# Sparse graph attention on one core: x loads and row stores on ScalarE's queue, six more adjacency tiles in phase 1

## The chip, the cores and the metric

The kernel runs on one core of one Trainium2 chip. The metric is the time of one execution on the device in microseconds (us). Three runs of the kernel before gave 538.22, 538.60 and 539.98 us, median 538.6. The profiled execution took 537.92 us, of which its trace covers a span of 536.1.

## The reference

N = 4096 nodes with D = 256 features, H = 8 heads of 64. The adjacency matrix is dense in memory (4096 x 4096 float32, 64 MB) but has about two ones in a row. All is float32.

```
adj  = maximum(adj, eye(N))
K, Q, V = x Wk[h], x Wq[h], x Wv[h]               # per head, 256 -> 64
att  = softmax(Q K^T / 8 - 1e16 (1 - adj))        # per head
y    = x + sum over heads of (att V) Wo[h]
out  = layernorm(y)                               # over the 256 features, no scale or shift
```

## The kernel before

The kernel gathers only the keys and values that a row's ones name. T = 32 tiles of 128 rows each, in two phases. Engines are PE (TensorE), DVE (VectorE), ACT (ScalarE), POOL (GpSimd) and SP (the queue for plain DMAs); each runs its instructions in order, and semaphores connect them.

**Phase 1** has 32 steps n. Step n loads 128 rows of x (`load_x`, 128 KB), transposes them on PE (`turn_x`), copies them on ACT (`copy_x`), multiplies by the key and value weights (`project`: 8 matmuls of 128x512), copies the two halves out of PSUM on ACT (`copy_kv`) into one of four places of the tile `row`, and stores them in the table `kv_table` in DRAM (`store`, 512 KB). On PE the order is `turn_x(n+1)`, `project(n)`, then perhaps a pack.

Between the steps adjacency tiles (2 MB each, `load_adj`) are scanned: `itself(t)` on DVE sets the diagonal, `pack(t)` on PE turns the tile's ones into numbers in PSUM (8 bf16 matmuls and a small one, counted by `adj_used`), `largest(t)` on DVE finds them, and every fourth tile `decode` turns them into lists of columns. `scans(n)` says which tiles step n scans: t = 0 to 19, three in four steps at first and two in five at the end (EARLY = 20). Tiles 20 to 23 (up to FIRST_LATE = 24) are scanned between the phases, and tiles 24 to 31 in the first eight steps of phase 2 (`late_tile`). There are 8 buffers for adjacency tiles: 0 and 1 in `adj_sb`, 2 to 7 in the arena, where the gathered rows of phase 2 will lie. Before, tiles from 20 on go to buffers 0 and 1 alone.

The 4096 rows are sorted by how many ones they have, in two groups of 16 tiles: `count_degrees`, `places`, `find_places` give each row its rank, POOL writes the lists to `order_table` in that order (`write_order`, 16 indirect DMAs a group) and reads them back (`read_order`), and `lists` on DVE turns them into indices (`near_ok`). Group 0 is sorted in phase 1, group 1 in phase 2.

**Phase 2** has 32 steps over sorted tiles, in the order ORDER, with CAP[t] neighbours (1 to 12, 114 in all). For each, POOL gathers 128 rows of x (`fetch_x`, up to 8 ahead: RING), and CAP[t] times 128 rows of `kv_table` into slots of the arena (`fetch`, 512 KB each; `rooms` gives each tile its slots and the tile whose `pv_ps` must be counted before), and last stores the result (`give`, 7 steps late). PE transposes x and makes the queries, DVE multiplies and sums (`score`, line 977), softens and weighs (line 1023), PE sums the weighted rows transposed (`accumulate`, line 596) and projects (line 608), ACT norms.

What sets the order around the change: SP's queue is written out by hand: in step n x of step n+4, the store of step n-1, then the adjacency tiles whose buffer step n-1 freed; the weights for phase 2 stand at n = 12. POOL begins phase 2 only when 20 tiles are scanned and all 32 stores have landed, since the gathered x lie in `row`.

Of the kernel before, what the change touches and what calls it, by code (L numbers as in the profile page):

```python
# [6 lines left out]
def graph_attention_resnorm_kernel(nc, x, adj, wks, wqs, wvs, wo, out):  # L7
# [8 lines left out]
    P = 128  # L16
# [29 lines left out]

    ORDER = [15, 12, 7, 13, 3, 10, 2, 9, 11, 0, 14, 5, 4, 8, 1, 6] + [GT + i for i in (2, 11, 12, 8, 4, 3, 10, 13, 1, 0, 5, 6, 14, 9, 7, 15)]
    CAP = [CAPS[i % GT] for i in ORDER]
    SLOTS = 25

    def rooms():

        user = [-1] * SLOTS
        plan = []
        for t, c in enumerate(CAP):
            a = min(range(SLOTS - c + 1), key=lambda a: (max(user[a:a + c]), a))
            plan.append((a, max(user[a:a + c]) + 1))
# [8 lines left out]
    EARLY = 20
    BETWEEN = 4
    FIRST_LATE = EARLY + BETWEEN
    BUFFERS = 8
    BUFFER = [t % BUFFERS if t < EARLY else t % 2 for t in range(T)]  # L70
    USES = [BUFFER[:t + 1].count(BUFFER[t]) for t in range(T)]
    LAST_USE = [max([e for e in range(t) if BUFFER[e] == BUFFER[t]], default=-1) for t in range(T)]
    BATCH = 4
    BATCHES = [(a, min(BATCH, T - a)) for a in range(0, T, BATCH)]
    STEPS = 4 + 4 * LEVELS + 1 + 3 * BATCH + 3
# [1 line left out]
    RING = 8  # L77
# [15 lines left out]
    with ctx:  # L93
# [18 lines left out]
        wo_sb = sb("wo_sb", [P, HC, D])  # L112
        eps = sb("eps", [P, 1])

        adj_sb = sb("adj_sb", [P, 2, 2, HALF])
        row = sb("row", [P, SIDES, 2 * HK + D])
        xT = sb("xT", [P, 2, DC, P])
        arena = sb("arena", [P, SLOTS, 2 * HK])

        keys = sb("keys", [P, BATCH, SEGS * 8], i32)  # L120
        col = sb("col", [P, BATCH, SEGS * 8], i32)
# [21 lines left out]

        spent = row[:].rearrange("p b c -> p (b c)")
        prod = spent[:, 0:PIECE * HK].rearrange("p (a c) -> p a c", c=HK)
        xq = spent[:, PIECE * HK:PIECE * HK + RING * D].rearrange("p (u d) -> p u d", d=D)
        lg = sb("lg", [P, SIDES, CAPS[0], H])
        pr = sb("pr", [P, SIDES, CAPS[0], H])
        mx = sb("mx", [P, SIDES, H])
# [9 lines left out]
        square = sb("square", [P, D])  # L159
        shift = sb("shift", [P, SIDES, 1])  # L160

        logits = adj_sb[:, 0, :, :].rearrange("p h m -> p (h m)")
        kT = adj_sb[0:KD, 1, :, :].rearrange("p h m -> p (h m)")
        spare = arena[:].rearrange("p a c -> p (a c)")
        taken = [0]

        def carve(shape):
# [154 lines left out]
        def adj_buffer(t):  # L322

            b = BUFFER[t]
            if b < 2:
                return adj_sb[:, b, :, :].rearrange("p h m -> p (h m)")
            return spare[:, (b - 2) * N:(b - 1) * N]

        def scans(n):
# [6 lines left out]

        @block.sync
        def _(sp):
            def load_x(n):

                if n >= 4:
                    sp.wait_ge(xT_ps, n - 3)
                sp.dma_start(row[:, n % 4, 2 * HK:], x_v[n, :, :]).then_inc(x_in[n % 4], 16)

            def store(n):

                sp.wait_ge(kv_copied, n * 2 + 2)
                sp.dma_start(kv_v[n, :, :], row[:, n % 4, 0:2 * HK]).then_inc(rows_out[n % 4], 16)
# [6 lines left out]
            load_x(0)
            for j, (wsrc, landed) in enumerate(((wks, wk_in), (wvs, wv_in))):
                for c in range(DC):
                    sp.dma_start(w[:, c, j * HK:(j + 1) * HK].rearrange("p (h k) -> p h k", h=H),
                                 wsrc[:, c * P:(c + 1) * P, :].rearrange("h p k -> p h k")).then_inc(landed, 16)
            for n in range(1, 4):  # L360
                load_x(n)
            load_adj(0)
            sp.wait_ge(column_ok, 2)
            sp.dma_start(column[1:2, :], column_lo[0:1, :]).then_inc(column_in, 16)
            for t in range(1, 4):
                load_adj(t)
            for n in range(T):
                if n + 4 < T:
                    load_x(n + 4)
                if 4 <= n + 4 < BUFFERS:  # L370
                    load_adj(n + 4)
                if n:
                    store(n - 1)
                    for t in range(BUFFERS, T):
                        if LAST_USE[t] in scans(n - 1):
                            load_adj(t)
                if n == WEIGHTS_AT:
                    for c in range(DC):
                        sp.dma_start(w[:, c, 2 * HK:].rearrange("p (h k) -> p h k", h=H),
                                     wqs[:, c * P:(c + 1) * P, :].rearrange("h p k -> p h k")).then_inc(wq_in, 16)  # L380
                    sp.dma_start(wo_sb[:], wo.rearrange("h k o -> (h k) o").rearrange("(c p) o -> p c o", p=P)).then_inc(wo_in, 16)
            store(T - 1)
            for t in range(BUFFERS, T):
                if LAST_USE[t] >= EARLY or LAST_USE[t] in scans(T - 1):
                    load_adj(t)
# [25 lines left out]
        def _(pool):  # L411
# [33 lines left out]
            write_order(0)  # L445
            read_order(0)
            pool.wait_ge(arena_zero, 1)
            pool.wait_ge(adj_used, EARLY)
            for b in range(4):
                pool.wait_ge(rows_out[b], 16 * (T // 4))  # L450

            def fetch_x(t):

                place = ORDER[t]
                pool.wait_ge(near_ok, t // GT + 1)
                if t >= RING:
                    pool.wait_ge(y_ps, t - RING + 1)
                nc.gpsimd.indirect_dma_start(xq[:, t % RING, :], None, x[:, :],  # L458
                                             bass.IndirectOffsetOnAxis(ap=near[:, place, 0:1], axis=0)).then_inc(xq_in[t % RING], 16)

            def fetch(t):

                place = ORDER[t]
                if ROOM[t][1]:
                    pool.wait_ge(pv_ps, ROOM[t][1])
                for a in range(CAP[t]):

                    nc.gpsimd.indirect_dma_start(gathered(t)[:, a, :], None, kv[:, :],  # L468
                                                 bass.IndirectOffsetOnAxis(ap=near[:, place, 1 + a:2 + a], axis=0),
                                                 bounds_check=N - 1, oob_is_err=False).then_inc(kv_in[t % RING], 16)  # L470
# [11 lines left out]
                return GT - 1 if t < GT - 1 and last >= GT else last  # L482

            asked = 0
            for t in range(X_AHEAD):
                fetch_x(t)
                asked += 1
            for t in range(T + LAG):
                if t < T:
                    fetch(t)  # L490
                while asked <= ahead(t):
                    fetch_x(asked)
                    asked += 1
# [11 lines left out]
        def _(pe):  # L505
# [18 lines left out]
            def turn_x(n):  # L524

                pe.wait_ge(x_in[n % 4], (n // 4 + 1) * 16)
                if n >= 2:
                    pe.wait_ge(xT_ok, n - 1)
                for c in range(DC):
                    last = nc.tensor.transpose(banks[XT + n % 2][:, c * P:(c + 1) * P],  # L530
                                               row[:, n % 4, 2 * HK + c * P:2 * HK + (c + 1) * P], ident[:])
                last.then_inc(xT_ps, 1)

            def project(n):
# [33 lines left out]
            def turned(t):  # L568

                pe.wait_ge(xq_in[t % RING], (t // RING + 1) * 16)  # L570
                for c in range(DC):
                    last = nc.tensor.transpose(banks[XQ_PS][:, c * P:(c + 1) * P], xq[:, t % RING, c * P:(c + 1) * P], ident[:])  # L572
                last.then_inc(xqT_ps, 1)

            def query(t):
# [25 lines left out]
            def project_sum(t):  # L601

                if t:
                    pe.wait_ge(joined, t)
                nc.tensor.matmul(banks[Y_PS][:, 0:D], ident[:], xq[:, t % RING, :], start=True, stop=False)
# [94 lines left out]
        def _(act):  # L700
            nc.scalar.preload_act_table_set("natural_log_exp_and_others")

            def copy_x(n):

                act.wait_ge(xT_ps, n + 1)
# [5 lines left out]
            def copy_kv(n):  # L711
# [406 lines left out]
```

## Time and profile before

| | |
|---|---|
| Median of three runs | 538.6 us |
| Profiled execution | 537.92 us, span 536.1 us |
| Granted clock of PE, mean | 0.882 of full speed |
| Busy | PE 412.1 us (77%), DVE 317.1 (59%), POOL 233.9 (44%), ACT 163.4 (30%) |
| DMA | 150.44 MB, mean 281 GB/s |
| DMA queues | 90.19 MB on the hardware queue (q1, SP), 59.90 MB on the software queue (q0, POOL) |

The page cuts the span in 40 slices of 13.4 us. Digits are the busy share in tenths:

```profile
PE   4866599998997996759969923957979695379970
DVE  1113302424143034189979999889896865999940
ACT  2211122222222321001523510524536352123770
POOL 2000000000004602773507777878777777758420
PEclk9979789998998999679989975978989897769996
DMA  8999999989946836999999640687778786646400
```

How to read it: phase 1 fills slices 1 to 16, phase 2 begins in slice 18. The DMA engines are full in slices 1 to 11, then again in slices 17 to 22; POOL's digit 7 or 8 is an engine that issues without a pause, since issuing gaps don't count as busy. In phase 2 the busy share of DVE is highest.

### The profile page before, as it was taken

The numbers are of one execution on the slowest core, as the hardware profiler recorded it, in microseconds if no ns is written. First come the engines' busy times: TensorE is split into PE (matmuls) and PEld (weight loads), VectorE is DVE, ScalarE is ACT, GpSimd is POOL, SyncE is SP. The second block draws the span as 40 slices with busy tenths as digits, with TensorE's granted clock in tenths as the row PEclk, the third lists the DMA queues.
The fourth block names the chain that finished last, engine by engine and source line by source line (L and its number), as shares of the span: only waits on it lengthen the run. The fifth ranks groups of instructions, "written<-read, shape, count | busy, mean of one in ns | idle before, by whom it ended". The sixth has DMA issues, their size and how long they took to land. (4 is left out here: it accounts for less than half of the span.)

```text
span 536.1 us, 5295 instructions
## 1 busy us (share of the span) xinstructions
PE 412.1 (77%) x1569; PEld 236.5 (44%) x1582; DVE 317.1 (59%) x801; ACT 163.4 (30%) x481; POOL 233.9 (44%) x226
## 2 busy tenths in 40 slices
PE   4866599998997996759969923957979695379970
PEld 2332244433333442225644712845757473267760
DVE  1113302424143034189979999889896865999940
ACT  2211122222222321001523510524536352123770
POOL 2000000000004602773507777878777777758420
PEclk9979789998998999679989975978989897769996
DMA  8999999989946836999999640687778786646400
GB/s 279 432 402 432 425 418 423 416 324 347 410 158 219 305 124 264 421 416 418 417 407 415 236 135 7 193 257 252 250 238 263 260 266 245 196 149 194 157 31 21
DMA packets 41294, 150.44 MB, mean 281 GB/s; under 512 B 13406, under 2 KB 18526, under 8 KB 37168
## 3 DMA queue, kind: packets, MB, share of 16 engines
q1 hardware_dynamic: 20624, 90.19, 42.3%
q0 software_dynamic: 20640, 59.90, 32.7%
q8 instruction: 14, 0.23, 0.2%
q14 instruction: 16, 0.13, 0.1%
HBM read 137.64 MB, written 21.25 MB: 296 GB/s over the span
## 5 line engine op out<-in xcount | busy, mean ns | idle before, releaser
L468 POOL DMA_INDIRECT arena<-kv_table,near x114 | 125.2, 1098 | 51.9 <-issue 33.6
L543 PE MATMUL bank<-w,xT 128*128 128x512 f32 x256 | 124.8, 634 | 0.0
L437 POOL DMA_INDIRECT order_table<-rec,rank x32 | 32.5, 1015 | 169.8 <-DVE rank L929 160.7
L596 PE MATMUL bank<-ident,arena 128*128 128x128 f32 x456 | 63.6, 297 | 55.4 <-DVE arena L1023 55.2
L848 DVE MAX8 keys<-bank 128x8 int32<-128x128 f32 x128 | 28.4, 284 | 119.2 <-PE bank L522 119.2
L596 PEld LDWEIGHTS bank<-ident,arena 128*128 128x128 f32 x456 | 57.5, 154 | 62.1 <-issue 59.0
L977 DVE TENSOR_TENSOR row<-arena,bank 128x1024 f32<-128x1024 f32 (+5 forms) x34 | 65.8, 1935 | 19.8 <-DMA arena<-kv_table,near 15.3
L581 PE MATMUL bank<-w,xT 128*128 128x512 f32 x128 | 71.3, 685 | 6.5 <-DVE lg L1008 5.6
L543 PEld LDWEIGHTS bank<-w,xT 128*128 128x128 f32 x256 | 50.3, 207 | 52.6 <-issue 52.6
L1023 DVE TENSOR_TENSOR arena<-arena,pr 128x1536 f32<-128x1536 f32 (+2 forms) x48 | 67.1, 1425 | 1.1
L980 DVE TENSOR_REDUCE lg<-row 128x16 f32<-128x1024 f32 (+5 forms) x34 | 66.0, 1941 | 1.2
L717 ACT COPY row<-bank 128x512 f32<-128x512 f32 x64 | 37.2, 586 | 91.7 <-PE bank L543 77.4
L608 PE MATMUL bank<-wo_sb,oT_sb 128*128 128x256 f32 x256 | 62.4, 388 | 0.5 <-ACT oT_sb L744 0.5
L608 PEld LDWEIGHTS bank<-wo_sb,oT_sb 128*128 128x128 f32 x256 | 49.9, 196 | 8.6 <-ACT oT_sb L744 1.5
L458 POOL DMA_INDIRECT row<-in_x_dram,near x32 | 33.2, 1036 | 40.3 <-PE bank L519 19.5
L475 POOL DMA_INDIRECT out_dram<-joined_sb,near x32 | 37.0, 1156 | 24.4 <-ACT joined_sb L772 16.8
L519 PE MATMUL bank<-adj_sb,digit 128*128 128x512 bf16 x137 | 37.3, 413 | 8.5 <-DVE adj_sb L842 7.8
L731 ACT COPY xT<-bank 128x256 f32<-128x256 f32 x32 | 11.9, 372 | 98.8 <-PE bank L572 98.8
L581 PEld LDWEIGHTS bank<-w,xT 128*128 128x128 f32 x128 | 25.5, 222 | 28.2 <-issue 20.7
L530 PE MATMUL bank<-ident,row 128*128 128x128 f32 x64 | 14.9, 319 | 26.9 <-DMA row<-in_x_dram 23.3
L744 ACT COPY oT_sb<-bank 128x512 f32<-128x512 f32 x32 | 18.8, 586 | 52.8 <-PE bank L596 52.8
L708 ACT COPY xT<-bank 128x256 f32<-128x256 f32 x32 | 12.0, 374 | 63.7 <-PE bank L530 63.7
(85 smaller groups left out, 352.4 us busy)
## 6 DMA issues: line engine op xcount, KB each, us to landing
adj_sb<-in_adj_dram SPq DMA_DIRECT2D x18, 2048.0 KB, 11.0
arena<-in_adj_dram SPq DMA_DIRECT2D x14, 2048.0 KB, 22.2
kv_table<-row SPq DMA_DIRECT2D x32, 512.0 KB, 12.2
row<-in_x_dram SPq DMA_DIRECT2D x32, 128.0 KB, 15.9
arena<-kv_table,near POOLq DMA_INDIRECT x114, 5.6
w<-in_L_gnn_Wks_dram SPq DMA_DIRECT2D x2, 256.0 KB, 3.1
w<-in_L_gnn_Wvs_dram SPq DMA_DIRECT2D x2, 256.0 KB, 3.9
w<-in_L_gnn_Wqs_dram SPq DMA_DIRECT2D x2, 256.0 KB, 17.8
```

What stands on the lines that cost most here:

```text
L458: nc.gpsimd.indirect_dma_start(xq[:, t % RING, :], None, x[:, :], bass.IndirectOffsetOnAxis(ap=near[:, place, 0:1], axis=0)).then_inc(xq_i ...
L468: nc.gpsimd.indirect_dma_start(gathered(t)[:, a, :], None, kv[:, :], bass.IndirectOffsetOnAxis(ap=near[:, place, 1 + a:2 + a], axis=0), bo ...
L475: nc.gpsimd.indirect_dma_start(out[:, :], bass.IndirectOffsetOnAxis(ap=near[:, ORDER[t], 0:1], axis=0), joined_sb[:, t % RESULTS, :], None ...
L519: last = nc.tensor.matmul(packed_ps, digit[:, k, :], halves[:, k * BANK:(k + 1) * BANK, 1], start=(k == 0), stop=False)
L543: last = nc.tensor.matmul(banks[KV + 2 * (n % 2) + j][:], xT[:, n % 2, c, :], w[:, c, j * HK:(j + 1) * HK], start=(c == 0), stop=(c == DC ...
L581: last = nc.tensor.matmul(banks[Q_PS + t % 2][:], xT[:, 0, c, :], w[:, c, 2 * HK:], start=(c == 0), stop=(c == DC - 1))
L596: last = nc.tensor.matmul(banks[OT_PS[t % 2]][:, k * P:(k + 1) * P], v[:, a, HK + k * P:HK + (k + 1) * P], ident[:], start=(a == 0 and k = ...
L608: last = nc.tensor.matmul(banks[Y_PS][:, 0:D], oT_sb[:, k, :], wo_sb[:, k, :], start=False, stop=(k == HC - 1))
L717: nc.scalar.copy(row[:, n % 4, j * HK:(j + 1) * HK], banks[KV + 2 * (n % 2) + j][:]).then_inc(kv_copied, 1)
L977: nc.vector.tensor_tensor(prod[:, 0:b - a, :], k[:, a:b, :], q.unsqueeze(1).to_broadcast([P, b - a, HK]), ALU.mult).then_inc(products, 1)
L980: nc.vector.tensor_reduce(lg[:, s, a:b, :], prod[:, 0:b - a, :].rearrange("p c (h k) -> p c h k", h=H), AX.X, ALU.add).then_inc(scores, 1)
L1023: nc.vector.tensor_tensor(val4[:, a:b], val4[:, a:b], p, ALU.mult).then_inc(weighted, 1)
```

## The change

ACT issues all x loads but the first and all row stores; SP keeps the first x load, the weights and all adjacency tiles, which it loads one after the other, each when its buffer is free. Tiles 20 to 23 now go to buffers 4 to 7 (free after packs 12 to 15), 24 and 25 to buffers 0 and 1 (free after packs 16 and 17), so that tiles up to 25 can be loaded in phase 1. `x` has a tile of its own, `row_x`, so x gathers on POOL wait only for the last transpose (`xT_ps`), four of them first; then `rows_stored` waits for the 32 stores. Each `fetch` waits for the scans of the tiles that lay in its slots (SCANNED: 19 to 24 for the first 25 slots, 31 or 32 for the last 8). `adj_sb` becomes slots 25 to 32 of the arena, which tiles from t = 12 on may use; `prod` and four of the eight x gathers stay in `row`.

```
-    BUFFER = [t % BUFFERS if t < EARLY else t % 2 for t in range(T)]
+    BUFFER = [t % BUFFERS if t < FIRST_LATE else t % 2 for t in range(T)]
+    SLOTS = 25
+    MORE = 8
+    MORE_FROM = 12
+    PER = N // (2 * HK)
...
+            n = SLOTS + MORE if t >= MORE_FROM else SLOTS
+            a = min(range(n - c + 1), key=lambda a: (max(user[a:a + c]), a))
...
+    def scanned_from(slot):
+        b = slot // PER + 2 if slot < SLOTS else (slot - SLOTS) // PER
+        return max([t for t in range(T) if BUFFER[t] == b], default=-1) + 1
+
+    SCANNED = [max(scanned_from(a) for a in range(ROOM[t][0], ROOM[t][0] + CAP[t])) for t in range(T)]
...
-        adj_sb = sb("adj_sb", [P, 2, 2, HALF])
-        row = sb("row", [P, SIDES, 2 * HK + D])
+        row = sb("row", [P, SIDES, 2 * HK])
+        row_x = sb("row_x", [P, SIDES, D])
-        arena = sb("arena", [P, SLOTS, 2 * HK])
+        arena = sb("arena", [P, SLOTS + MORE, 2 * HK])
...
+        adj_sb = arena[:, SLOTS:SLOTS + MORE, :].rearrange("p a c -> p (a c)")
...
         @block.sync
         def _(sp):
+            sp.dma_start(row_x[:, 0, :], x_v[0, :, :]).then_inc(x_in[0], 16)
...
             load_adj(0)
             sp.wait_ge(column_ok, 2)
             sp.dma_start(column[1:2, :], column_lo[0:1, :]).then_inc(column_in, 16)
-            for t in range(1, 4):
+            for t in range(1, T):
                 load_adj(t)
-            for n in range(T):
-                if n + 4 < T:
-                    load_x(n + 4)
-                if 4 <= n + 4 < BUFFERS:
-                    load_adj(n + 4)
-                if n:
-                    store(n - 1)
-                    for t in range(BUFFERS, T):
-                        if LAST_USE[t] in scans(n - 1):
-                            load_adj(t)
-                if n == WEIGHTS_AT:
+                if t == WEIGHTS_AT:
...
@@ POOL
-            pool.wait_ge(adj_used, EARLY)
-            for b in range(4):
-                pool.wait_ge(rows_out[b], 16 * (T // 4))
+            def rows_stored():
+                for b in range(4):
+                    pool.wait_ge(rows_out[b], 16 * (T // 4))
...
             def fetch_x(t):
+                if t == 0:
+                    pool.wait_ge(xT_ps, T)
...
             def fetch(t):
+                pool.wait_ge(adj_used, SCANNED[t])
...
-            for t in range(X_AHEAD):
+            for t in range(SIDES):
                 fetch_x(t)
                 asked += 1
+            rows_stored()
...
@@ ACT
+            def load_x(n):
+                if n >= 4:
+                    act.wait_ge(xT_ps, n - 3)
+                nc.scalar.dma_start(row_x[:, n % 4, :], x_v[n, :, :]).then_inc(x_in[n % 4], 16)
+
+            def store(n):
+                act.wait_ge(kv_copied, n * 2 + 2)
+                nc.scalar.dma_start(kv_v[n, :, :], row[:, n % 4, :]).then_inc(rows_out[n % 4], 16)
...
+            for n in range(1, 4):
+                load_x(n)
             copy_x(0)
+            load_x(4)
             for n in range(T):
                 if n + 1 < T:
                     copy_x(n + 1)
+                if n + 5 < T:
+                    load_x(n + 5)
                 copy_kv(n)
+                store(n)
```

## Rows read from the trace of the kernel before

**Rows 1.** Windows of the stages: from:to, length, then each engine busy (instructions), clock, DMA share, GB/s.

```profile
core 0: us, PE busy (x) PEld busy (x) DVE busy (x) ACT busy (x) POOL busy (x), PEclk, DMA share, GB/s
0.00:8.00 8.00, 1.12 (x4) 0.76 (x5) 2.40 (x13) 1.66 (x2) 3.59 (x14) 1.00 0.88 219
8.00:131.00 123.00, 103.20 (x294) 43.77 (x298) 33.94 (x175) 27.02 (x54) 0.00 (x0) 0.91 0.99 400
131.00:205.00 74.00, 69.91 (x201) 30.05 (x203) 21.45 (x109) 20.18 (x40) 16.72 (x17) 0.96 0.65 245
205.00:237.70 32.70, 20.31 (x58) 7.10 (x57) 12.55 (x67) 1.70 (x4) 21.64 (x22) 0.77 0.97 393
237.70:282.20 44.50, 37.20 (x154) 23.37 (x158) 40.08 (x114) 13.46 (x45) 15.52 (x16) 0.88 1.01 412
282.20:471.00 188.80, 134.49 (x623) 95.46 (x621) 163.52 (x258) 70.24 (x238) 147.87 (x136) 0.85 0.68 229
```

**Rows 2.** Timeline of PE in phase 1: start, length, line, operation, [idle before <-releaser].

```profile
30.93 0.69 PE L530 MATMUL bank<-ident,row 128*128 128x128 f32 x2 [6.25 <-DMA row<-in_x_dram]
31.40 5.21 PE L543 MATMUL bank<-w,xT 128*128 128x512 f32 x8
...
67.16 6.10 PE L543 MATMUL bank<-w,xT 128*128 128x512 f32 x8
...
91.11 3.60 PE L543 MATMUL bank<-w,xT 128*128 128x512 f32 x8
...
97.03 3.60 PE L543 MATMUL bank<-w,xT 128*128 128x512 f32 x8
...
100.69 3.60 PE L543 MATMUL bank<-w,xT 128*128 128x512 f32 x8
...
204.82 1.97 PE L519 MATMUL bank<-adj_sb,digit 128*128 128x512 bf16 x8
```

**Rows 3.** Waits of PE from 8 to 205 us: total, times, longest.

```profile
PE bank L530 <- DMA row<-in_x_dram: 23.3, 8, 6.2
```

**Rows 4.** DMA from 8 to 131 us: issues with size and median time to landing.

```profile
DMA packets 9721, 49.20 MB, mean 400 GB/s; under 512 B 2909, under 2 KB 5469, under 8 KB 7389
...
arena<-in_adj_dram SPq DMA_DIRECT2D x14, 2048.0 KB, 22.2
...
row<-in_x_dram SPq DMA_DIRECT2D x19, 128.0 KB, 20.3
```

**Rows 5.** DMA from 131 to 205 us.

```profile
kv_table<-row SPq DMA_DIRECT2D x13, 512.0 KB, 2.8
...
row<-in_x_dram SPq DMA_DIRECT2D x9, 128.0 KB, 5.8
```

**Rows 6.** Timeline of SP's queue, two issues while it is full.

```profile
45.52 1.46 SPq L343 DMA_DIRECT2D row<-in_x_dram  x1
47.03 4.81 SPq L348 DMA_DIRECT2D kv_table<-row  x1
```

**Rows 7.** Timeline of DVE between the phases.

```profile
205.48 0.43 DVE L936 SCALAR_TENSOR_TENSOR near<-srt 128x272 int32<-128x272 int32 x1
...
229.44 0.29 DVE L842 TENSOR_TENSOR adj_sb<-adj_sb,ident 128x128 f32<-128x128 f32 x1 [7.52 <-DMA adj_sb<-in_adj_dram]
229.65 0.88 DVE L848 MAX8 keys<-bank 128x8 int32<-128x128 f32 x4
...
237.70 0.68 DVE L977 TENSOR_TENSOR row<-arena,bank 128x512 f32<-128x512 f32 x1
```

**Rows 8.** Timeline of POOL: first gather of x, first row of the tile with 12.

```profile
209.45 0.99 POOL L458 DMA_INDIRECT row<-in_x_dram,near  x1 [19.48 <-PE bank L519]
...
282.18 1.02 POOL L468 DMA_INDIRECT arena<-kv_table,near  x1 [13.22 <-PE bank L596]
```

**Rows 9.** DMA from 205 to 300 us.

```profile
adj_sb<-in_adj_dram SPq DMA_DIRECT2D x10, 2048.0 KB, 10.9
arena<-kv_table,near POOLq DMA_INDIRECT x36, 17.8
```

**Rows 10.** Waits of DVE from 237.8 us to the end.

```profile
DVE row L977 <- DMA arena<-kv_table,near: 15.3, 5, 6.1
```

More of the change, by code:

```diff
@@ L48, in graph_attention_resnorm_kernel @@
     CAP = [CAPS[i % GT] for i in ORDER]
+    EARLY = 20
+    BETWEEN = 4
+    FIRST_LATE = EARLY + BETWEEN
+    BUFFERS = 8
+    BUFFER = [t % BUFFERS if t < FIRST_LATE else t % 2 for t in range(T)]
+    USES = [BUFFER[:t + 1].count(BUFFER[t]) for t in range(T)]
+    LAST_USE = [max([e for e in range(t) if BUFFER[e] == BUFFER[t]], default=-1) for t in range(T)]
     SLOTS = 25
+    MORE = 8
+    MORE_FROM = 12
+    PER = N // (2 * HK)
     def rooms():
-        user = [-1] * SLOTS
+        user = [-1] * (SLOTS + MORE)
         plan = []
         for t, c in enumerate(CAP):
-            a = min(range(SLOTS - c + 1), key=lambda a: (max(user[a:a + c]), a))
+            n = SLOTS + MORE if t >= MORE_FROM else SLOTS
+            a = min(range(n - c + 1), key=lambda a: (max(user[a:a + c]), a))
             plan.append((a, max(user[a:a + c]) + 1))
@@ L61, in graph_attention_resnorm_kernel @@
     ROOM = rooms()
+    def scanned_from(slot):
+        b = slot // PER + 2 if slot < SLOTS else (slot - SLOTS) // PER
+        return max([t for t in range(T) if BUFFER[t] == b], default=-1) + 1
+    SCANNED = [max(scanned_from(a) for a in range(ROOM[t][0], ROOM[t][0] + CAP[t])) for t in range(T)]
     PIECE = 6
     WEIGHED = 3
[L66 to L69, printed above, removed]
-    BUFFER = [t % BUFFERS if t < EARLY else t % 2 for t in range(T)]
-    USES = [BUFFER[:t + 1].count(BUFFER[t]) for t in range(T)]
-    LAST_USE = [max([e for e in range(t) if BUFFER[e] == BUFFER[t]], default=-1) for t in range(T)]
     BATCH = 4
@@ L145, in graph_attention_resnorm_kernel @@
         prod = spent[:, 0:PIECE * HK].rearrange("p (a c) -> p a c", c=HK)
-        xq = spent[:, PIECE * HK:PIECE * HK + RING * D].rearrange("p (u d) -> p u d", d=D)
+        later_x = spent[:, (SIDES - 1) * 2 * HK:].rearrange("p (u d) -> p u d", d=D)
         lg = sb("lg", [P, SIDES, CAPS[0], H])
@@ L160, in graph_attention_resnorm_kernel @@
         shift = sb("shift", [P, SIDES, 1])
-        logits = adj_sb[:, 0, :, :].rearrange("p h m -> p (h m)")
-        kT = adj_sb[0:KD, 1, :, :].rearrange("p h m -> p (h m)")
-        spare = arena[:].rearrange("p a c -> p (a c)")
+        adj_sb = arena[:, SLOTS:SLOTS + MORE, :].rearrange("p a c -> p (a c)")
+        logits = adj_sb[:, 0:N]
+        kT = adj_sb[0:KD, N:2 * N]
+        spare = arena[:, 0:SLOTS, :].rearrange("p a c -> p (a c)")
         taken = [0]
@@ L312, in graph_attention_resnorm_kernel, with xq @@
         out_t = out.rearrange("(t p) d -> t p d", p=P)
+        def xq(t):
+            u = t % RING
+            return row_x[:, u, :] if u < SIDES else later_x[:, u - SIDES, :]
         def gathered(t):
@@ L325, in adj_buffer @@
             if b < 2:
-                return adj_sb[:, b, :, :].rearrange("p h m -> p (h m)")
+                return adj_sb[:, b * N:(b + 1) * N]
             return spare[:, (b - 2) * N:(b - 1) * N]
@@ L338, in _ @@
         def _(sp):
[L339 to L348, printed above, removed]
+            sp.dma_start(row_x[:, 0, :], x_v[0, :, :]).then_inc(x_in[0], 16)
+            for j, (wsrc, landed) in enumerate(((wks, wk_in), (wvs, wv_in))):
+                for c in range(DC):
+                    sp.dma_start(w[:, c, j * HK:(j + 1) * HK].rearrange("p (h k) -> p h k", h=H),
+                                 wsrc[:, c * P:(c + 1) * P, :].rearrange("h p k -> p h k")).then_inc(landed, 16)
             def load_adj(t):
@@ L353, in load_adj @@
                 sp.dma_start(adj_buffer(t), adj_t[t, :, :]).then_inc(adj_in[BUFFER[t]], 16)
[L355 to L361, printed above, removed]
             load_adj(0)
@@ L381, in _ @@
                     sp.dma_start(wo_sb[:], wo.rearrange("h k o -> (h k) o").rearrange("(c p) o -> p c o", p=P)).then_inc(wo_in, 16)
[L382 to L385, printed above, removed]
             sp.wait_ge(flag_ok, 1)
@@ L455, in fetch_x @@
                 pool.wait_ge(near_ok, t // GT + 1)
+                if t == 0:
+                    pool.wait_ge(xT_ps, T)
                 if t >= RING:
                     pool.wait_ge(y_ps, t - RING + 1)
-                nc.gpsimd.indirect_dma_start(xq[:, t % RING, :], None, x[:, :],
+                nc.gpsimd.indirect_dma_start(xq(t), None, x[:, :],
                                              bass.IndirectOffsetOnAxis(ap=near[:, place, 0:1], axis=0)).then_inc(xq_in[t % RING], 16)
@@ L530, in turn_x @@
                     last = nc.tensor.transpose(banks[XT + n % 2][:, c * P:(c + 1) * P],
-                                               row[:, n % 4, 2 * HK + c * P:2 * HK + (c + 1) * P], ident[:])
+                                               row_x[:, n % 4, c * P:(c + 1) * P], ident[:])
                 last.then_inc(xT_ps, 1)
@@ L571, in turned @@
                 for c in range(DC):
-                    last = nc.tensor.transpose(banks[XQ_PS][:, c * P:(c + 1) * P], xq[:, t % RING, c * P:(c + 1) * P], ident[:])
+                    last = nc.tensor.transpose(banks[XQ_PS][:, c * P:(c + 1) * P], xq(t)[:, c * P:(c + 1) * P], ident[:])
                 last.then_inc(xqT_ps, 1)
@@ L604, in project_sum @@
                     pe.wait_ge(joined, t)
-                nc.tensor.matmul(banks[Y_PS][:, 0:D], ident[:], xq[:, t % RING, :], start=True, stop=False)
+                nc.tensor.matmul(banks[Y_PS][:, 0:D], ident[:], xq(t), start=True, stop=False)
                 pe.wait_ge(oT_copied, t + 1)
```

## The prediction

> **What bounds the kernel now.** I read the windows of the stages first, then the TensorE timeline and waits, then the DMA answers of each stage, and last the DVE and POOL timelines around the change of phase. Call E the end of the last projection, D the start of the first score on DVE.
>
> From 8 to 131 us the DMA engines are full (share 0.99, 400 GB/s) while PE is not (103.2 of 123 us, clock 0.91). From 131 to 205 it is the reverse: PE 69.9 of 74 us, DMA share 0.65, 245 GB/s. From 205 to 282 DMA is full again, DVE first nearly idle (12.6 of 32.7 us), then full (40.1 of 44.5). From 282 to 471 DVE (163.5 of 188.8) and POOL (136 operations, one every 1.39 us) set the pace together [rows 1].
>
> In the first stretch PE waits for x: eight waits, 23.3 us [rows 3], the first of them (3.2 us before 8 us) for the first tiles. An x load takes 20.3 us from issue to landing there, and 5.8 us when the backlog is gone; it is small (128 KB) but stands in SP's one queue behind adjacency tiles of 2 MB [rows 4, 5]. Behind a wait PE also starts at the lower of its two clocks (1.2 instead of 2.4 GHz; the stretch has 0.91 granted on the mean [rows 1]): eight projection matmuls take 3.60 us at the full clock, 5.21 and 6.10 us behind waits [rows 2]. E is 205.0: the pack behind the last projection starts at 204.82 [rows 2]. D is 237.70. Between them DVE waits for adjacency tiles (7.52 us for the tile 24 alone [rows 7]), which could be asked for only when their two buffers were free, after 205.
>
> **x loads and stores on ScalarE's queue.** Removed from SP: 32 x loads, 32 stores and their waits. Added to ACT: the same 64. With x in time, PE has this to do: one n every 3.66 us (97.03 to 100.69), and 2.26 us more with a pack (91.11 to 97.03 is 5.92) [rows 2]. Bound below: nothing is gained, E = 205. Bound above: all x waits go, 23.3 - 3.2 = 20.1 us, and with them the slow matmuls, which I put at 7 us (four such groups, 1.6 and 2.5 us over 3.60 in the two shown). That is E = 178.
>
> But DMA is full in this stretch, and bytes have to come before packs can. In PE's ideal order pack 15 falls at 8.0 + 1.4 (the first matmuls at the low clock) + 22 x 3.66 + 15 x 2.26 = 123.8 us. By then are needed 16 tiles x 2.10 MB = 33.6, 26 x loads of 0.131 = 3.4, 22 stores of 0.524 = 11.5, weights 2.1: 50.6 MB. The first 8 us move 1.75 MB (219 GB/s), the rest at 400 GB/s takes 122.1 us, so it is there at 130.1. PE must wait some 6.3 us before pack 15; with the weights' loads (moved ahead on SP, right behind tile 12) I take 7.6. For pack 19 the same sum gives 162 us against 167 + 7.6 (8.0 + 1.4 + 30 x 3.66 + 19 x 2.26, and 5 for the wait on DVE ahead of the counting of places and the low clock behind it, which stays), so the debt doesn't grow. Such waits come in about three pieces with the low clock behind each, 1.6 us a piece: 5 us back. E' = 205.0 - 20.1 - 7 + 7.6 + 5 = 190.5 us. The range of this term is 180 to 205.
>
> What the 64 issues cost ACT: in the quiet stretch ACT works 20.18 us for 40 copies, three a tile, so 1.51 us per n [rows 1]. Two issues at the short SP price (0.3 to 0.5 us) bring it to some 2.4, under the 3.66 of PE; the copies wait for PE anyway. Cost taken: 0. Behind a store's wait (for ACT's own copy just before) stands the next x copy, whose consumer is one projection, 3.4 us, away. This cover is gone if an issue takes as long as on SP with its queue full: 1.46 us for x, 4.81 for a store [rows 6]. A store lands 2.8 us after issue when nothing is ahead of it [rows 5]; that ACT reuses a row slot after four tiles costs nothing then.
>
> The trace shows two queues active together only from 205 on: adjacency tiles land after 10.9 us while row gathers take 17.8 [rows 9], so a tile of 2 MB gets about half (2.1 MB in 10.9 us is 193 of 402 GB/s) and neither queue stands behind the other. The Trainium skill says the same in DMA: Bandwidth & Descriptors, section "Queues, rings and completion order": each DMA engine takes turns between the queue rows, packet by packet. By that rule an x load would no longer stand behind 2 MB tiles. The Trainium skill, on the same page under "Rules for kernel authors", also says that spreading DMAs over SP, ACT and GpSimd for bandwidth doesn't help and saves only issue time; taken alone it would leave E at 205. The trace here fits both: bytes per second won't rise, the order will.
>
> **Tiles 20 to 25 in phase 1.** Tiles 20 to 23 go to the arena's buffers when packs 12 to 15 are done, 24 and 25 to the two of adj_sb after 16 and 17. Four tiles, 8.4 MB, leave the full stretch after 205. Until tile 24 has landed, 77.6 - 2.1 = 75.5 MB have to move: 8 + 73.7 / 0.400 = 192.3 us. It is wanted at E' + 8 = 198.5, so it is in time.
>
> Then the gap from E to D: packs 20 to 23 run without a wait, 4 x 2.26 = 9.1 us. DVE's lists stand ready 0.9 us after E (205.48 + 0.43 [rows 7]) and its scans keep up with the packs. From the start of scan 23's maxima to the first score are 8.05 us (229.65 to 237.70: the decode of four tiles). D' = E' + 9.1 + 0.25 + 8.05 = E' + 17.4 = 207.9, against E + 32.7 before: 15.3 us of this part. The bounds are 0 (another tile is awaited instead) and 15.3. D comes 29.8 us earlier in all.
>
> **x gathers wait for the last transpose, rows for slots.** POOL started 4.45 us after E (209.45 [rows 8]), behind the last row store. Now x gathers start at E' + 0.9 (with the lists), four of them, 5.1 us; the row gathers follow at about E' + 6 to 7, when the last store, sharing with the rest of the tiles, has landed (2.8 to 6 us). POOL issues one operation per 1.28 us (22 in 28.3 us [rows 1, 8]). The rows of tile 4 (12 rows, 7 x gathers) are issued by E' + 24 and wanted at D + 19.8 in before's order, E' + 37. The slots' waits (`adj_used` 19 to 24) are met at E' + 9.1 at the latest, before POOL reaches slot 16. From E' + 4 to that score must move 6.3 + 0.9 + two tiles 4.2 + a rest of 2 = 13.4 MB, 33.5 us at 400 GB/s: E' + 37.5. This is a tie; I take 1 us of waits on DVE there (bounds 0 and 10) and 1 us for tiles 26 to 28, each wanted 10 to 13 us after its issue against 10.9 to land.
>
> **Arena 8 slots wider, from tile 12.** POOL's wait at 282.18 (13.22 us [rows 8]) is for the slots of tile 9, which aren't touched: it ends with the fifth accumulate, at D + 44.5, and POOL gets there earlier (24 rows, 6 more x gathers, 2 stores of results: 32 x 1.28 = 41 us behind E' + 6.5, so E' + 48 = D' + 30), so this gate keeps its distance to D. Behind it POOL is busy without a pause, and DVE waits 15.3 us for rows [rows 10], not for slots. The wider arena saves 0 (bounds 0 and 4); its 32 further waits on POOL, all met, cost 0 to 1 us. I take 0.
>
> **Sum.** -29.8 + 2 = -27.8 us. The profiled execution takes 537.9 us (span 536.1 and 1.8 around it): 510.1. The median of the runs shown is 0.7 us above it, so 511.
>
> **Rivals.**
> - The queue doesn't matter: E stays at 205 because DMA is full and x is late by its bytes. For it: share 0.99. Against: from 131 on the share is 0.65, so bytes were brought ahead of need. Only the gap shrinks: 537.9 - 15.3 + 1 = 524. Chance 0.18. The Trainium skill's rule on spreading DMAs (DMA: Bandwidth & Descriptors, "Rules for kernel authors") leads to this result.
> - The gathers become the late ones: POOL's head start on DVE falls from 28.3 us (209.45 to 237.70) to 17.4 - 6.5 = 11 for rows, while gathers under a full DMA take 17.8 us to land. If DVE waits the difference between 17.8 and 11 and 3 us more: 511 + 9 = 520. Chance 0.14. For it: rows 9. Against: four tiles less compete.
> - Slower: ACT's issues block. While SP's queue is full, a store issue takes 4.81 us and an x issue 1.46. On ACT this makes a tile 4.81 + 1.46 + 1.51 = 7.8 us, for the 22 tiles up to pack 15: 8 + 172 + (10 x 3.66 + 4 x 2.26 + 5) 50 = 230 for E', D' = 247.6, 10 us later: 548. It decides from a tile of 7.35 us on, issues of 5.8 us together. For it: SP blocks so today. Against: this queue holds at most four x loads and four stores, 2.6 MB, where SP's held several tiles. Chance 0.08.
> - It doesn't do what it says: tiles 24 and 25 come too late for DVE and x still waits: within 3 us of 538. Chance 0.04.
> - The forecast: 511, own range 502 to 517. Chance 0.56.
>
> The range takes in all but the slower ones and the upper tail: 500 to 527. What a measurement here can tell from no change is 0.3%, 1.6 us. Faster 0.88, same 0.04, slower 0.08.
>
> **What would show it.** PE's waits on x gone before 131 us (under 3 us), waits on tiles (`adj_used` late, DVE's line 842) of some 8 us in their place; the DMA share near 1.0 until about 192; ACT's issues at 0.3 to 0.5 us; E' near 190, D' - E' near 17; POOL's first row gather at E' + 6 to 7; the stages behind D' + 44 as long as before. It is wrong if E' stays over 200, if issues on ACT are longer than 2 us on average, or if DVE waits more than 5 us for rows between D' and D' + 44.

## The result, and the profile after

The changed kernel takes 530.6 us (median of 4 runs, 529.6 to 533.9) against 538.4: a ratio of 0.986, 95% interval 0.982 to 0.991. It is faster by 1.4%, little more than a quarter of what was forecast, and lies outside the range of 500 to 527. The profiled execution took 530.6 us, span 528.8. One of the four executions of run e1 below ran in a slower state that the chip shows at times, and is left out of its figures.

Windows of the stages of the changed kernel, with the bounds of [rows 1]; columns as there:

```profile
8.00:131.00 123.00, 98.65 (x281) 41.49 (x280) 32.85 (x170) 25.84 (x51) 0.00 (x0) 0.92 1.02 423
131.00:205.00 74.00, 70.69 (x210) 30.25 (x209) 19.42 (x96) 20.71 (x41) 16.71 (x17) 0.96 0.81 312
205.00:237.70 32.70, 28.56 (x92) 11.36 (x91) 27.60 (x116) 3.98 (x10) 21.30 (x22) 0.90 0.76 277
237.70:282.20 44.50, 36.71 (x168) 23.88 (x167) 36.58 (x98) 15.73 (x53) 23.90 (x23) 0.92 1.02 414
```

More bytes move in both parts of phase 1 (423 for 400 GB/s, 312 for 245), yet PE does less in the first (98.65 for 103.20 us, 281 matmuls for 294): DMA is busy with something PE doesn't need yet. Between 205 and 237.7 DVE is busy 27.6 us where it had 12.6: that is the gain.

Timelines of the changed kernel, PE at the end of phase 1 and DVE and POOL behind it:

```profile
201.19 7.03 PE L542 MATMUL bank<-w,xT 128*128 128x512 f32 x16
208.72 0.43 DVE L952 SCALAR_TENSOR_TENSOR near<-srt 128x272 int32<-128x272 int32 x1
217.08 0.89 DVE L864 MAX8 keys<-bank 128x8 int32<-128x128 f32 x4 [1.15 <-PE bank L521]
224.83 0.68 DVE L993 TENSOR_TENSOR row<-arena,bank 128x512 f32<-128x512 f32 x1
209.99 0.99 POOL L455 DMA_INDIRECT row_x<-in_x_dram,near  x1 [17.38 <-DVE near L952]
215.09 1.01 POOL L466 DMA_INDIRECT arena<-kv_table,near  x1 [0.30 <-issue]
273.47 1.02 POOL L466 DMA_INDIRECT arena<-kv_table,near  x1 [14.20 <-PE bank L595]
```

The last projection ends at E = 208.2 (before 205.0) and the first score starts at D = 224.8 (before 237.7 [rows 7]). The gate of the tile with 12 rows, where POOL waits for the fifth accumulate, opens at 273.5 (282.2 [rows 8]); the span ends at 528.8 (536.1). The account, in us against before:

| part | forecast | measured |
|---|---|---|
| up to E | -14.5 | +3.2 |
| E to D | -15.3 | -16.1 (32.7 to 16.6) |
| D to the gate | +2 | +4.2 (44.5 to 48.6) |
| gate to the end | 0 | +1.4 (253.9 to 255.3) |
| sum | -27.8 | -7.3 |

So 17.7 of the 20.5 us that are missing were lost in phase 1. Waits of PE (8 to 215 us) and of ACT (8 to 205 us) in the changed kernel, then the time from issue to landing of its x loads from 8 to 131 us:

```profile
PE bank L529 <- DMA row_x<-in_x_dram: 24.3, 6, 7.5
ACT row L727 <- DMA kv_table<-row: 30.0, 6, 5.2
DMA to landing us min/median/max: 6.7/23.7/42.6
```

PE's waits for x, which were to go, are where they were (23.3 us before [rows 3]). An x load now takes 23.7 us (median) to land, longer than behind the tiles on SP's queue (20.3 [rows 4]), and ACT waits 30.0 us for stores.

### The profile page after: what moved, and what is told of

It reads as the page before. It is cut to its first block and busy times, and to the rows that moved or that the text cites. A ratio compares the mean times of both kernels' runs of the same rounds, so it can differ in the third digit from the quotient of the medians.

```text
span 528.8 us, 5328 instructions
## 1 busy us (share of the span) xinstructions
PE 409.0 (77%) x1582; PEld 235.3 (44%) x1582; DVE 316.5 (60%) x801; ACT 164.3 (31%) x481; POOL 236.4 (45%) x226
## 5 line engine op out<-in xcount | busy, mean ns | idle before, releaser
L466 POOL DMA_INDIRECT arena<-kv_table,near x114 | 127.0, 1114 | 48.6 <-issue 34.5
L542 PE MATMUL bank<-w,xT 128*128 128x512 f32 x256 | 125.4, 637 | 1.7 <-DMA w<-in_L_gnn_Wks_dram 1.7
L595 PE MATMUL bank<-ident,arena 128*128 128x128 f32 x456 | 64.9, 301 | 59.1 <-DVE arena L1039 58.9
L542 PEld LDWEIGHTS bank<-w,xT 128*128 128x128 f32 x256 | 50.3, 207 | 54.9 <-issue 54.4
L580 PE MATMUL bank<-w,xT 128*128 128x512 f32 x128 | 66.6, 646 | 3.1 <-DVE lg L1024 2.1
L518 PE MATMUL bank<-arena,digit 128*128 128x512 bf16 x256 | 65.0, 396 | 0.0
L473 POOL DMA_INDIRECT out_dram<-joined_sb,near x32 | 37.6, 1174 | 28.7 <-ACT joined_sb L788 21.1
L518 PEld LDWEIGHTS bank<-arena,digit 128*128 128x128 bf16 x256 | 24.9, 98 | 39.0 <-issue 14.7
L529 PE MATMUL bank<-ident,row_x 128*128 128x128 f32 x64 | 14.6, 317 | 28.0 <-DMA row_x<-in_x_dram 24.3
L580 PEld LDWEIGHTS bank<-w,xT 128*128 128x128 f32 x128 | 24.1, 210 | 23.2 <-issue 19.3
## 6 DMA issues: line engine op xcount, KB each, us to landing
kv_table<-row ACTq DMA_DIRECT2D x32, 512.0 KB, 11.3
wo_sb<-in_L_gnn_Wo_dram SPq DMA_DIRECT2D x1, 512.0 KB, 16.5
```

Of the source, the lines that this page charges most:

```text
L473: nc.gpsimd.indirect_dma_start(out[:, :], bass.IndirectOffsetOnAxis(ap=near[:, ORDER[t], 0:1], axis=0), joined_sb[:, t % RESULTS, :], None ...
L518: last = nc.tensor.matmul(packed_ps, digit[:, k, :], halves[:, k * BANK:(k + 1) * BANK, 1], start=(k == 0), stop=False)
L542: last = nc.tensor.matmul(banks[KV + 2 * (n % 2) + j][:], xT[:, n % 2, c, :], w[:, c, j * HK:(j + 1) * HK], start=(c == 0), stop=(c == DC ...
L580: last = nc.tensor.matmul(banks[Q_PS + t % 2][:], xT[:, 0, c, :], w[:, c, 2 * HK:], start=(c == 0), stop=(c == DC - 1))
L595: last = nc.tensor.matmul(banks[OT_PS[t % 2]][:, k * P:(k + 1) * P], v[:, a, HK + k * P:HK + (k + 1) * P], ident[:], start=(a == 0 and k = ...
```

## Why: the queues take turns by packet, and the tiles' packets are 16 KB

DMA of the changed kernel from 36 to 84 us, by queue: packets, MB, share (q1 is SP, q10 ACT):

```profile
q1 hardware_dynamic: 1561, 16.62, 81.9%
q10 hardware_dynamic: 1575, 3.63, 19.1%
```

The two queues moved the same number of packets, 1561 and 1575, but 16.62 and 3.63 MB. A row of an adjacency tile is 16 KB (4096 float32), a row of x 1 KB, a row of `kv_table` 4 KB. The mean packet of q1 is smaller than 16 KB here, since weights in pieces of 256 bytes (64 float32) come into this stretch at its end. The window from 48 to 60 us lies ahead of them:

```profile
DMA packets 608, 5.10 MB, mean 425 GB/s; under 512 B 65, under 2 KB 210, under 8 KB 338
...
q1 hardware_dynamic: 303, 4.42, 86.7%
q10 hardware_dynamic: 305, 0.67, 14.2%
```

Of the 608 packets 270 are over 8 KB, and q1's 4.42 MB over 270 is 16.4 KB (an estimate, as q1's few small packets are in it): a tile's row moves as one packet. If each of the 16 DMA engines moves one packet of SP for one of ACT, the x load and the store of one step (8 rows of each on an engine) take 8 x (16 + 1) + 8 x (16 + 4) = 296 KB, or 11.4 us at 26 GB/s an engine (422 GB/s over 16). PE of the changed kernel in that stretch:

```profile
51.72 0.69 PE L529 MATMUL bank<-ident,row_x 128*128 128x128 f32 x2 [5.38 <-DMA row_x<-in_x_dram]
52.20 6.38 PE L542 MATMUL bank<-w,xT 128*128 128x512 f32 x8
63.10 0.44 PE L529 MATMUL bank<-ident,row_x 128*128 128x128 f32 x2 [2.40 <-DMA row_x<-in_x_dram]
74.49 0.69 PE L529 MATMUL bank<-ident,row_x 128*128 128x128 f32 x2 [7.52 <-DMA row_x<-in_x_dram]
```

The transposes that wait for x start 11.38 and 11.39 us apart, where PE needs 3.7 to 5.9 for a step. That ACT's queue is served one packet for one of SP's is theory 1. Theory 3 is its rival: the DMA engines are full and x is late by its bytes.

## The experiments

Every kernel was timed beside the kernel before, e1 to e4 on one chip, e5 to e8 on a second, e9 to e12 on a third, so between these groups the ratios are the fairer comparison. E, D and the gate are read in each trace as above.

| run | median us | ratio (95%) | E | D | gate | span |
|---|---|---|---|---|---|---|
| before | 538 to 540 | 1 | 205.0 | 237.7 | 282.2 | 536.1 |
| changed | 530.6 | 0.986 (0.982 to 0.991) | 208.2 | 224.8 | 273.5 | 528.8 |
| e1, tiles only, x on SP | 528.6 | 0.981 (0.975 to 0.988) | see e10 | | | |
| e2, 4 KB all tiles | 517.7 | 0.961 (0.955 to 0.966) | 189.8 | 209.7 | 260.8 | 516.2 |
| e3, 8 KB all tiles | 515.6 | 0.959 (0.953 to 0.964) | 184.6 | 204.6 | 258.4 | 513.4 |
| e4, 4 KB tiles 0-25 | 513.6 | 0.956 (0.950 to 0.961) | 188.7 | 208.5 | 256.9 | 511.2 |
| e5, before with 4 KB | 557.3 | 1.034 (1.027 to 1.040) | 209.2 | 248.7 | 300.6 | 558.1 |
| e6, x alone on ACT | 525.6 | 0.975 (0.969 to 0.982) | 199.6 | 216.3 | 268.3 | 524.6 |
| e7, e4 with narrow arena | 515.8 | 0.958 (0.953 to 0.964) | 189.8 | 209.4 | 257.3 | 513.6 |
| e8, 8 KB 0-25, pack 24 first | 512.0 | 0.951 (0.945 to 0.956) | 184.0 | 204.4 | 253.4 | 510.3 |
| e9, changed again | 533.2 | 0.991 (0.988 to 0.993) | 209.5 | 226.1 | 275.9 | 532.1 |
| e10, tiles only, x on SP | 530.9 | 0.986 (0.982 to 0.991) | 204.4 | 221.1 | 272.6 | 529.2 |
| e11, 8 KB 0-25 | 511.0 | 0.950 (0.946 to 0.954) | 181.3 | 206.7 | 255.1 | 510.7 |
| e12, 8 and 4 KB, pack 24 first | 508.4 | 0.945 (0.942 to 0.949) | 181.7 | 202.5 | 250.6 | 506.9 |

**Packets of 4 and 8 KB (e2, e3).** Bytes, queues and order of the changed kernel are kept; a tile is loaded by CUT[t] DMAs, each a block of columns:

```
-                sp.dma_start(adj_buffer(t), adj_t[t, :, :]).then_inc(adj_in[BUFFER[t]], 16)
+                k = N // CUT[t]
+                for c in range(CUT[t]):
+                    sp.dma_start(adj_buffer(t)[:, c * k:(c + 1) * k], adj_t[t, :, c * k:(c + 1) * k]).then_inc(adj_in[BUFFER[t]], 16)
```

The count that DVE waits for (`USES`, not shown) grows with the pieces.

> The changed kernel, with each adjacency tile loaded by four DMAs of 1024 columns, so packets of 4 KB instead of 16 KB; the bytes are the same. Theory 1 (turns by packet): x and store of one tile take 8 x (4+1) + 8 x (4+4) = 104 KB per DMA engine, 3.9 us at 26.4 GB/s, instead of 11.4; the x waits of 24.3 us fall under 3 us and E comes to 188 to 196. In phase 2 late tiles may then land later, up to 20 us. Time 510 to 520. Theory 3 (x is late by its bytes, the DMA engines being full; packets don't matter): x waits stay over 18 us, E stays at 205 to 210, time 528 to 533.

> As the 4 KB run, but two DMAs a tile, packets of 8 KB. Theory 1: x and store of one tile take 8 x (8+1) + 8 x (8+4) = 168 KB per engine, 6.4 us, between 11.4 and 3.9: x waits 5 to 15 us, E 195 to 203, time 517 to 526. Theory 3: no change, 528 to 533.

E fell by 18.4 and 23.6 us, and the time to 517.7 and 515.6, with the bytes unchanged: theory 3 is out. The queues of e3 from 36 to 84 us:

```profile
q1 hardware_dynamic: 2088, 15.25, 76.4%
q10 hardware_dynamic: 2091, 4.75, 25.2%
```

Again equal packets, 2088 and 2091, now at 15.25 and 4.75 MB. In this trace two transposes that wait for x start at 85.48 and 92.04 us, 6.56 apart; theory 1 gave 6.4. Before that PE made some 9 steps in these 48 us (28 copies on ACT, three a step) where ACT's queue moved the bytes of 7 (4.75 MB at 0.655 a step), so it seems to have lived on the four places for x and rows until they were used up; this is worked out, not measured. The windows from 36 to 84 us, of before, of the changed kernel and of e3, each in a fence of its own:

```profile
36.00:84.00 48.00, 37.26 (x101) 15.70 (x103) 10.78 (x56) 9.37 (x19) 0.00 (x0) 0.86 1.01 418
```

```profile
36.00:84.00 48.00, 30.29 (x82) 12.51 (x81) 11.08 (x57) 6.93 (x15) 0.00 (x0) 0.86 1.01 422
```

```profile
36.00:84.00 48.00, 48.00 (x152) 20.33 (x150) 20.73 (x108) 14.46 (x28) 0.00 (x0) 1.00 1.02 418
```

The bytes per second are within 1% (418, 422, 418), and so is the DMA share; PE is busy 37.3, 30.3 and all 48 us. A full DMA says nothing of whose bytes it moves. The Trainium skill says that the DMA engines take turns between the queue rows packet by packet (DMA: Bandwidth & Descriptors, "Queues, rings and completion order"); for SP's and ACT's queues the packet counts above agree, for rows of 1 KB and more.

e3 was to lie between the changed kernel and e2 (E 195 to 203), and beat both at E. What theory 1 left out is the other side: with 4 KB the x and store traffic is served at once (30.2% of the time in e2), and PE waits for tiles instead:

```profile
PE bank L521 <- DVE arena L861: 10.3, 5, 4.8
```

That is e2; e3 has 4.3 us of it. The sum differs too: from 8 to 131 us e2 moved 387 GB/s and e3 408, at a DMA share of 1.00 and 1.02. How much of the 5 us at E each of the two makes was not separated.

**4 KB in phase 1 alone (e4).** `CUT[t]` is 4 for t < 26 and 1 behind.

> 4 KB packets for tiles 0 to 25 alone; tiles 26 to 31 in one DMA of 16 KB packets. Theory 1 with turns also between tiles and row gathers: E as in the 4 KB run (188 to 196), and tiles 26 to 31 land in 10 to 12 us instead of later, so the time is 0 to 8 us below the 4 KB run. If gathers and tiles don't share by packet size, both runs are the same within 1 us.

4.1 us below e2 in the median, though the intervals of the ratios overlap; E is alike (188.7, 189.8), and from D to the gate it takes 48.5 us against 51.1. DVE's waits for tiles from 200 to 300 us, first in e2, then in e4:

```profile
DVE arena L861 <- DMA arena<-in_adj_dram: 12.1, 4, 4.3
```

```profile
DVE arena L861 <- DMA arena<-in_adj_dram: 5.3, 2, 4.3
```

The late tiles do come sooner when whole. The medians to landing hide it, 10.8 us for a whole tile and 11.2 for a piece of 512 KB, as a tile is complete only with its last piece.

**The kernel before with 4 KB packets (e5).** The same edit on the kernel before, everything on SP's queue.

> The kernel before, all on SP's queue, with every adjacency tile loaded by four DMAs of 4 KB packets. Theory 1 (turns by packet between queues): in one queue there is nothing to take turns with, so packets of another size change nothing in phase 1: x waits 18 to 26 us, E at 202 to 208, time 535 to 541. Rival (small packets are better by themselves, whatever the queues): x waits under 10 us, E under 198, time under 530.

In one queue small packets bring nothing to phase 1: x waits 25.2 us, E 209.2, 1 us above what theory 1 gave. But this run is 18 us slower than before, against an expected 535 to 541, so the expectation missed what 4 KB packets do behind phase 1. E to D takes 39.5 us (32.7), D to the gate 51.9 (44.5), the gate to the end 257.5 (253.9), and DVE waits 34.3 us for tiles from 200 to 300 us where it waited 19.5. The queues from 222 to 246 us, where SP loads tiles and POOL gathers rows, first before, then e5:

```profile
DMA packets 1507, 10.01 MB, mean 417 GB/s; under 512 B 218, under 2 KB 218, under 8 KB 1122
...
q1 hardware_dynamic: 432, 6.29, 62.3%
q0 software_dynamic: 1074, 3.70, 38.7%
```

```profile
DMA packets 2750, 9.77 MB, mean 407 GB/s; under 512 B 368, under 2 KB 368, under 8 KB 2748
...
q1 hardware_dynamic: 1344, 4.89, 51.4%
q0 software_dynamic: 1404, 4.86, 51.0%
```

With 4 KB rows on both, SP's and POOL's queues move nearly equal packets too, and so equal bytes; with 16 KB rows POOL's queue moves 2.5 packets for one of SP's, and the tiles get 63% of the bytes. From these bytes a tile of 2.10 MB takes 8.0 us before and 10.3 in e5 (an estimate), and in e5 DVE starts on tiles at 220.8, 230.7 and 240.7 us. That fits the longer waits between E and the gate; the 4 us at E and behind the gate, and why POOL's queue gets 2.5 packets beside 16 KB rows where ACT's gets one, stay open.

**Only x on ACT (e6).** Stores go back to SP's queue, each followed by the tile loads that its step allows:

```
-                store(n)
...
@@ SP
+            for n in range(1, T + 1):
+                store(n - 1)
...
```

> The changed kernel with 16 KB packets, but only the x loads on ACT's queue; the stores go back to SP's queue. Theory 1: an x load alone takes 8 x (16+1) = 136 KB per engine, 5.2 us, about a step of PE (5.4), so PE's x waits fall from 24.3 to under 8 us; the stores stand behind tiles of 2 MB on SP, so ACT's waits for a free row slot grow from 30 to 40 us or more and hold PE through PSUM. E 195 to 206, time 518 to 530. Rival (ACT's queue is served late whatever stands in it): x waits stay over 18 us, E over 205.

PE has no x wait left. ACT waits 109.2 us for its stores (18 times) and PE waits for ACT in turn (18.5 us); E = 199.6:

```profile
PE bank L554 <- ACT xT L725: 18.5, 2, 14.3
ACT row L734 <- DMA kv_table<-row: 109.2, 18, 22.0
```

The rival, that ACT's queue is served late whatever stands in it, falls: its x loads land in 9.4 us (median of 36 to 84 us) beside SP's full queue.

**The rest of the change without the queue (e1, e10).** x loads and stores are on SP's queue in the order of before; buffers, `row_x`, POOL's waits and arena are the changed kernel's. The rows come from its second run, e10, timed beside e9.

> Only one part of the change: the buffers of tiles 20 to 25, row_x, the POOL waits and the wider arena stay, but x loads and row stores are on SP's queue again, in the order of before. Theory 1 (turns by packet: ACT's small packets each stand behind one 16 KB packet of an adjacency tile, so ACT's queue gets 18% of the bytes and x is late): the move to ACT's queue gained nothing, E is near 205 (204 to 208), D - E near 17, time 526 to 531, the same as or up to 3 us faster than the changed kernel. Theory 2 (ACT's queue does help and something else in the change holds E back, such as the early tiles): E is later than the changed kernel's 208 by 5 us or more, time over 534.

> The changed kernel once more, on the same chip as the next run, to set the two beside each other. 528 to 534, E near 208.

> x loads and stores on SP's queue, the rest of the change kept, beside the changed kernel on one chip. Theory 1 (ACT's queue under 16 KB packets gives nothing): 1 to 5 us below the changed kernel, E near 205. Rival (the move to ACT is what the change gains): 3 us or more above it.

528.6 us in e1, and 530.9 against 533.2 in the pair, with intervals that overlap; E is 204.4 against 209.5, and PE waits 21.1 us for x in both. So what the change gains is the other part, the gap from E to D, and the move to ACT's queue, as it is, gained nothing and cost up to 5 us of E. Together with 8 KB packets the same move is worth some 20 us (e11, on the same chip: 511.0 against 530.9); packets of 8 KB with everything on SP's queue were not run.

**The wider arena (e7).** `MORE_FROM = 99` in e4, so that no tile uses the further slots.

> The run with 4 KB packets for tiles 0 to 25, with the arena's eight further slots unused (tiles from 12 on keep to the first 25). My step: the wider arena saves 0 to 4 us, likeliest 0: 512 to 518, the POOL wait for slots near the end (4.5 us before) comes back without moving the end. Rival: the wider arena carries part of the gain, 517 to 522.

515.8 against 513.6: the wider arena is worth 2 us or nothing (the intervals of the ratios overlap), within the bounds of 0 to 4.

**What phase 2 gives back (e8, e11).** Both runs have 8 KB packets for tiles 0 to 25; in e8 PE also packs tile 24 ahead of the first x transposes of phase 2:

```
-            for t in range(EARLY, FIRST_LATE):
+            for t in range(EARLY, FIRST_LATE + 1):
...
-                if late_tile(v) is not None:
+                if v and late_tile(v) is not None:
```

> 8 KB packets for tiles 0 to 25, 16 KB behind, and pack 24 on PE moved ahead of the first x transposes of phase 2, so that the load of tile 26 starts some 6 us earlier. Theory 4 (what phase 2 gives back, 4 us up to the gate of the tile with 12 rows, is the wait for late adjacency tiles that start too close to the scores): DVE's wait for tiles 26 and 27 (1 to 3 us) goes and D to the gate falls from 48.5 to 45 or 46 us, time 507 to 512. Rival (it is the row gathers, whose head start fell from 28 to about 10 us): DVE waits 3 to 6 us for rows instead, time 511 to 516.

> 8 KB packets for tiles 0 to 25, pack 24 where the changed kernel has it. If the earlier load of tile 26 is worth what phase 2 gives back, this is 3 us or more above the run with pack 24 first (512.0); if it is the row gathers, within 1.5 us of it. E near 184.

e11 is 1.0 us below e8 and their ratios are 0.950 and 0.951, so an earlier load of tile 26 is not what the time hangs on. DVE's waits in e8 from D to the gate:

```profile
DVE row L996 <- DMA arena<-kv_table,near: 5.4, 2, 3.8
DVE row L996 <- issue: 3.7, 2, 3.1
DVE arena L861 <- DMA arena<-in_adj_dram: 1.2, 1, 1.2
```

Rows are awaited, as the rival had it, and D to the gate takes 49.0 us where theory 4 gave 45 or 46. And D itself hangs on rows in these two: DVE waits 3.8 us for them ahead of the first score in e8, 8.8 in e11. POOL starts them at 198.5 and 198.3 us, more than 14 us after E. DVE and POOL in e8:

```profile
204.39 0.69 DVE L996 TENSOR_TENSOR row<-arena,bank 128x512 f32<-128x512 f32 x1 [3.79 <-DMA arena<-kv_table,near]
187.32 0.94 POOL L458 DMA_INDIRECT row_x<-in_x_dram,near  x1 [0.30 <-issue]
198.46 1.01 POOL L469 DMA_INDIRECT arena<-kv_table,near  x1 [10.20 <-DMA kv_table<-row]
```

POOL stands 10.2 us behind the last stores, which share with tiles 20 to 25.

**Stores ahead of the last tiles (e12).** `CUT[t]` is 2 for t < 20, 4 for 20 to 25, 1 behind, with pack 24 first.

> 8 KB packets for tiles 0 to 19, 4 KB for 20 to 25, 16 KB behind, pack 24 first. If the last stores landing late (POOL waits 10 us for them in the 8 KB run) is what holds the row gathers back, they start 5 us or more earlier against E and the time is 509 to 511. If it is the sum of the bytes (all stores and tiles to 25 are there at 198 whatever their order), tile 24 comes late instead and the time stays at 511 to 514.

POOL's first row is issued at 190.84, 9.2 us after E, where e8 needed 14.5; D is 202.5 and the time 508.4 us, slightly below what either side gave. The rows come sooner, and in exchange a tile comes late: DVE waits 3.9 us for tile 24. So the order of the bytes decides here, but the sum still shows. The ratio is 0.945 of before (0.942 to 0.949), against 0.951 and 0.950 of e8 and e11, with intervals that overlap; in times, e12 and e11 barely meet (507.6 to 509.0, 509.0 to 513.5).

## Why the prediction was wrong, step by step

- **E' = 190.5: wrong, 208.2.** The step that failed is "adjacency tiles land after 10.9 us while row gathers take 17.8, so a tile gets about half and neither queue stands behind the other". It carried a share in bytes from POOL's queue over to ACT's. Beside 16 KB rows POOL's queue moves some 2.5 packets for one of SP's, ACT's moves one, of 1 or 4 KB. The sentence beside it had the rule, packet by packet, but not the packets' sizes. PE's step by the working was 3.66 us, 5.92 with a pack; ACT's queue took 11.4.
- **The sum of the bytes: near the mark where x comes in time, with 4 KB packets.** It had PE's x waits go, some 7.6 us of waits for tiles come, and E at 190.5. e4 and e2, which do bring x in time, have E at 188.7 and 189.8 with 10.4 and 10.3 us of waits for tiles. With 8 KB packets E comes at 181.3 to 184.6, 6 to 9 us ahead of the sum, which took 400 GB/s from the row of before; these runs moved 408 to 417 up to 131 us. In e8, POOL's wait for the last stores ends at 198.5, where the same sum for everything up to tile 25 gives 8 + 75.8 / 0.400 = 197.5.
- **ACT's issues: right in price, but not in what stands behind them.** The median from 8 to 131 us is 0.334 us for x and 0.350 for stores, in a full stretch too, with one x issue of 1.34. The slower rival, that they block, didn't come. But ACT waited 30.0 us for stores to land before it could reuse a row slot, and the prediction had put that at nothing.
- **E to D: right in the number, in part by luck.** 16.6 us for 17.4; packs and lists ran as told, the first row gather came at E + 6.9 (forecast 6 to 7). But it came so with E at 208.2, when the early tiles had all landed (131 GB/s from 208 to 216 us). Where E does lie near the forecast's 190.5, in e4 and e2, the rows start at E + 8.9 and 9.1 and E to D takes 19.8 and 19.9 us, with 8 KB packets 20.0 to 25.4. At the E that it forecast, the prediction would have been some 2 us short here.
- **D to the gate: +4.2 for +2.** DVE's waits there are 6.8 us against 2.9. The tie that was priced at 1 us each for rows and tiles went against both: 2.9 us for one tile, and 3.9 ahead of scores, for which the profile names no releaser ("issue"), as it names none for the 2.6 of before. In e8 rows are the larger part; how it splits in the changed kernel wasn't tried.
- **Wider arena: in its bounds**, 2 us or nothing for a forecast of 0.
- **Rivals.** "The queue doesn't matter", 524 us, came nearest in its course, but for another reason: E stayed because ACT's packets are small, not because bytes were short; it also left out the 4 us of phase 2 and the 3 us that E came later. Of the three signs that the prediction named for being wrong, E' over 200 came true. ACT's issues over 2 us didn't, and DVE's waits for rows between D' and D' + 44 are 3.9 us at most, under the 5 named; only with the tile's wait are they over.

## What to carry to other kernels

Before small transfers are moved to a queue of their own beside a queue of large ones, compare the bytes in one packet on each: on SP's and ACT's queues the small ones got one packet for each large one while both were full, so their share was the ratio of the sizes. Cutting the large loads to 8 or 4 KB a row was worth more here (13 to 20 us) than the whole change (8 us), but on one queue it gained nothing in the same stretch and lost 18 us in all, where the tiles then met POOL's gathers. By e4 beside e2 it seems best to cut the loads that meet small transfers and leave whole those that meet gathers, but that difference, 4.1 us, is not far out of the noise. And read a shared queue by packets as well as by bytes: the row that gives one gives the other.

## What the runs showed of the hardware

- SP's and ACT's queues, both full, moved equal numbers of packets in 48 us: 1561 and 1575 with 16 KB rows, 2088 and 2091 with 8 KB rows. The bytes split 82 to 18 and 76 to 24.
- This held down to short stretches (303 and 305 in 12 us), but not where SP's queue carried weights in pieces of 256 bytes, from 84 to 92 us of the changed kernel:

```profile
q1 hardware_dynamic: 2202, 1.44, 55.9%
q10 hardware_dynamic: 814, 1.72, 54.7%
```

- SP's queue and POOL's moved 1344 and 1404 packets in 24 us with 4 KB rows on both, but 432 and 1074 with 16 KB rows on SP's.
- A row of 16 KB moved as one packet (16.4 KB a packet over 8 KB). The sum depends a little on the size: from 36 to 84 us it was 422 GB/s with 16 KB, 418 with 8 and 411 with 4 (changed kernel, e3, e2), and beside row gathers, from 222 to 246 us, 417 with 16 KB and 407 with 4 (before, e5).
